# Counting edges of a graph network: fields added on VectorE, unrolled groups over rotating PSUM banks, a ring of eight one-hot buffers, first layer norm inside the count

## The chip, the cores and the metric

The kernel runs on one core of one Trainium2 chip. The metric is the device time of one execution in microseconds (us). The engines are named as in the profile: PE is TensorE (matmul), PEld its weight load, DVE is VectorE, ACT is ScalarE, POOL is GpSimd, SP is SyncE, which here only issues DMAs.

## The reference, cut to what matters

A graph of 625 nodes with 256 features and 20,000 edges passes through four pairs of a graph layer and an expert layer, each behind a layer norm and added to x:

```
edge_index = jnp.stack([src, dst])
x = x + _L0_gnn_ref(_layernorm(x, axis=-1), edge_index, L0_gnn_Wq, ...)
x = x + _L0_ffn_ref(_layernorm(x, axis=-1)[None], L0_ffn_Wg, ...)[0]
...
x = x + _L3_ffn_ref(_layernorm(x, axis=-1)[None], L3_ffn_router_w, ...)[0]
```

Every graph layer sums over the edges. The kernel does not gather by edge: it first counts, for each pair of a destination and a source, how many edges join them, into a 625 x 625 table C. Attention is then computed densely over all pairs, with the logarithm of the count added to the score. The change is in the making of C alone, which stands at the start of the program and is done once.

## The kernel before, in words

**Counting by one-hots.** The edges are laid out on 125 partitions (R), 160 on each. A block is one column: 125 edges, one on each partition. For a block DVE writes two one-hot tiles in 16-bit floats: OHD (625 wide), 1 at the destination of the partition's edge (L1125), and OHS (313 wide), non-zero at the source (L1127). The sources are folded in two: a source in the lower half is marked with 1, one in the upper half with 4096, so that two counts share one 32-bit word (`src_lo`, `src_val`). PE then multiplies: for each of T = 5 tiles of 125 destinations one matmul of OHD's columns with OHS, 125 x 313, added up in PSUM bank t over the blocks of a group (L555). There are 5 groups (GROUPS) of 32 blocks (GROUP); the group loop is a hardware loop (`Fori`) on PE, DVE, ACT and POOL, the loop over its blocks is written out.

**The ring.** The one-hot buffers are a ring of RING = 4. DVE waits for `onehot_free` before it writes a block, PE for `onehot_ready` before it multiplies one.

**After a group.** ACT waits until the last block of the group is done and copies the five banks as int32 to CI, which lies in VS (L893, `counts_free`); the first matmul of the next group on tile t waits for the copy of that tile. In block 8 of the next group (`b == 2 * RING`) DVE takes CI apart into its two 12-bit fields (`unpack`, L1119 and L1120) in LNC. ACT turns these into floats in LNC2 (L890, `converted`), and POOL adds LNC2 to C (L491, `counted`). The first round of this handles zeros that POOL wrote into VS beforehand (L486). Behind the loop DVE unpacks the last group and adds it to C itself (L1142, `count_all`).

**Around it.** DVE first turns the edge numbers into floats (L1087 to L1093), waits for all of POOL's constants, waits for the input X and makes the first layer norm (`normalise("l0g", X, Z)`: statistics L1100 and L1103, variance L1105, a power on POOL at L445, and five scalings L1110), and only then enters the group loop. POOL issues its DMAs, makes the constants (`iota_n`, L412, is the row of node numbers that the one-hots compare with), issues the first layer's weights (`layer_weights(0)`), raises the power, and clears VS and C (L486, L487). Behind the count PE turns Z and projects it, ACT copies C into LNC2 (L944, behind `count_all`) and takes logarithms, and the first attention begins.

Of the kernel before, what the change touches and what calls it, by code (L numbers as in the profile page):

```python
# [13 lines left out]
F16 = mybir.dt.float16  # L14
# [3 lines left out]
ALU = mybir.AluOpType  # L18
ACT = mybir.ActivationFunctionType
AX = mybir.AxisListType  # L20

N, D, EDGES = 625, 256, 20000
R, T = 125, 5
P, KC = 128, D // 128
SPLITS = [(0, 512), (512, N - 512)]
HALF = 313
FIELD = 12
PER_BLOCK, BLOCKS, GROUPS = R, EDGES // R, 5
GROUP = BLOCKS // GROUPS
RING = 4  # L30
NEVER = -1.0e30
# [56 lines left out]
def graph_network(nc, a, out):  # L88
    with ExitStack() as ctx:
# [3 lines left out]
        def sem(name):  # L93
            return ctx.enter_context(nc.semaphore(name))


        X = sb("X", [R, T, D])
        Z = sb("Z", [R, T, D])
        XT = sb("XT", [P, KC, N])
        QT = sb("QT", [P, KC, N])  # L100
        KT = sb("KT", [P, KC, N])
        VS = sb("VS", [R, T, 2 * D])
        HT = sb("HT", [P, 8, N])
        C = sb("C", [R, T, 2 * HALF])
        LNC = sb("LNC", [R, T, 2 * HALF])
        LNC2 = sb("LNC2", [R, T, 2 * HALF])
        CT = sb("CT", [R, T, N])
        WA = [sb(f"WA{s}", [P, 2 * KC * 682]) for s in range(2)]
# [18 lines left out]
        SG = sb("SG", [P, 2, N])  # L127
        OHD = SG[0:R, :, :].bitcast(F16).rearrange("p a (b n) -> p (a b) n", n=N)
        OHS = QT[0:R, :, :].rearrange("p c n -> p (c n)")[:, 0:RING * HALF // 2].bitcast(F16)\
            .rearrange("p (b n) -> p b n", n=HALF)  # L130

# [106 lines left out]
        fields_out = sem("fields_out")  # L238
        converted = sem("converted")
        counted = sem("counted")  # L240
        count_all = sem("count_all")
# [162 lines left out]
        def _(pool):  # L404
            own = Steps(pool, pool_step)
            pool.dma_start(vec[:, :], a["vec"]).then_inc(in_small, 16)
            pool.dma_start(rows[:, :], a["rows"].partition_broadcast(R)).then_inc(in_small, 16)
# [3 lines left out]

            pool.iota(iota_n[:, :], [[1, N + 1]], base=1, channel_multiplier=0, allow_small_or_imprecise_dtypes=True)\  # L412
                .then_inc(consts, 1)
            pool.iota(iota8[:, :, :], [[0, T], [1, EXPERTS]], base=0, channel_multiplier=0,
# [24 lines left out]
            def layer_weights(i):  # L439
                pool.dma_start(GQK[:, :, :, :], a["l0_wqk"][i]).then_inc(in_graph_w, 16)  # L440
                pool.dma_start(GVS[:, :, :], a["l0_wvs"][i]).then_inc(in_graph_w, 16)
# [28 lines left out]
            def two_parts():  # L470
# [3 lines left out]
                for k in range(1, T * HEADS["l2"], 2):  # L474
# [6 lines left out]
                    pool.wait_ge(leaky_done, T * HEADS["l1"] + k // 2 + 1)  # L481

            layer_weights(0)
            pool.wait_ge(consts, 5)
            ln_power("l0g")
            pool.memset(VS[:, :, 0:HALF], 0.0).then_inc(converted, 1)  # L486
            pool.memset(C[:, :, :], 0.0).then_inc(counted, 1)  # L487
            with pool.Fori(0, GROUPS) as g:
                pool.wait_ge(counted, g + 1)
                pool.wait_ge(converted, g + 2)  # L490
                nc.gpsimd.tensor_tensor(C[:, :, :], C[:, :, :], LNC2[:, :, :], ALU.add).then_inc(counted, 1)  # L491
            pool.wait_ge(counted, GROUPS + 1)

            pool.wait_ge(count_copied, 1)
# [29 lines left out]
        def _(pe):  # L524
# [18 lines left out]
            def keep_warm(bank, n):  # L543

                for _ in range(n):
                    pe.matmul(bank, ident[:, :], ident[:, :], start=True, stop=True)  # L546

            pe.sem_inc(onehot_free, RING)
            with pe.Fori(0, GROUPS) as g:
                for b in range(GROUP):  # L550
                    pe.wait_ge(onehot_ready, g * GROUP + (b + 1))
                    for t in range(T):
                        if b == 0:
                            pe.wait_ge(counts_free, g * T + (t + 1))
                        last = pe.matmul(PS[0:R, t, 0:HALF], OHD[:, b % RING, t * R:(t + 1) * R],  # L555
                                         OHS[:, b % RING, :], start=(b == 0), stop=(b == GROUP - 1))
                    last.then_inc(onehot_free, 1)
            pe.wait_ge(consts, 5)
            keep_warm(PS[:, 7, 0:128], 8)
            pe.wait_ge(counts_free, T * GROUPS + T)  # L560

# [320 lines left out]
        def _(act):  # L882
            own = Steps(act, act_step)
            act.sem_inc(h_free, 2)
            act.wait_ge(in_small, 64)
            own.step(act.activation(bq8[:, :], vcol("bq", 0, 6), ACT.Copy, scale=0.125))
            with act.Fori(0, GROUPS) as g:
                act.wait_ge(fields_out, 2 * g + 2)
                act.wait_ge(counted, g + 1)
                act.activation(LNC2[:, :, :], FIELDS, ACT.Copy).then_inc(converted, 1)  # L890
                act.wait_ge(onehot_free, g * GROUP + (GROUP + RING))
                for t in range(T):
                    act.activation(CI[:, t, :], PS[0:R, t, 0:HALF], ACT.Copy).then_inc(counts_free, 1)  # L893

# [184 lines left out]
        def _(dve):  # L1079
            own = Steps(dve, vec_step)  # L1080
            v = nc.vector
            v.sem_inc(y_free, 2)
            v.sem_inc(counts_free, T)

# [9 lines left out]
            own.wait()  # L1094
            dve.wait_ge(consts, 5)

# [16 lines left out]

            dve.wait_ge(in_x, 16)
            normalise("l0g", X, Z)

            def unpack():

                return (v.tensor_scalar(FIELDS[:, :, 0:HALF], CI, 2 ** FIELD - 1, None, ALU.bitwise_and),  # L1119
                        v.tensor_scalar(FIELDS[:, :, HALF:2 * HALF], CI, FIELD, None, ALU.logical_shift_right))  # L1120

            with dve.Fori(0, GROUPS) as g:
                for b in range(GROUP):
                    dve.wait_ge(onehot_free, g * GROUP + (b + 1))
                    v.tensor_scalar(OHD[:, b % RING, :], iota_n[0:R, 0:N], dst_f[:, bass.ds(g * GROUP + b, 1)], None,  # L1125
                                    ALU.is_equal)
                    v.tensor_scalar(OHS[:, b % RING, :], iota_n[0:R, 0:HALF], src_lo[:, bass.ds(g * GROUP + b, 1)],  # L1127
                                    src_val[:, bass.ds(g * GROUP + b, 1)], ALU.is_equal, ALU.mult)\
                     .then_inc(onehot_ready, 1)
                    if b == 2 * RING:  # L1130

                        dve.wait_ge(counts_free, g * T + T)
                        dve.wait_ge(converted, g + 1)
                        for field in unpack():
                            field.then_inc(fields_out, 1)
            dve.wait_ge(counts_free, GROUPS * T + T)
            dve.wait_ge(converted, GROUPS + 1)
            for field in unpack():
                own.step(field)
            dve.wait_ge(counted, GROUPS + 1)  # L1140
            own.wait()
            v.tensor_tensor(C[:, :, :], C[:, :, :], FIELDS, ALU.add).then_inc(count_all, 1)  # L1142
            dve.wait_ge(count_all, 1)
# [606 lines left out]
```

## Time and profile before

| what | us |
|---|---|
| three runs: median (lowest to highest) | 1549.16 (1548.82 to 1560.59) |
| profiled execution: span, first to last instruction | 1547.6 |
| what the median run has beside that span | 1.6 |
| PE busy (share of the span) | 1409.5 (91%) |
| DVE busy | 733.5 (47%) |
| ACT busy | 428.5 (28%) |
| POOL busy | 187.4 (12%) |
| PE, matmuls of the count, L555, x800 | 127.0 |
| DVE, both one-hots, L1127 and L1125, x160 each | 90.2 + 61.4 |

The profile gives the span of the profiled execution and no time of its own beside it; the runs' times hold the span and what lies around it. The busy shares are means over stages with different limits; the count is one stage, from the start to about 199 us.

### The profile page before, as it was taken

How to read it: one execution, taken by the hardware profiler on the slowest of the kernel's cores; microseconds unless marked ns; L12 is line 12 of the kernel's file. 1: busy time of each engine (PE TensorE's matmuls, PEld its weight loads, DVE VectorE, ACT ScalarE, POOL GpSimd, SP SyncE). 2: the span in 40 equal slices, each digit the busy share in tenths (PEclk: the TensorE clock that was granted, in tenths of full speed). 3: DMA queues.
4: the chain of work that ended last, by engine and by line, in shares of the span. 5: the costliest groups of instructions: out<-in, count | busy, mean ns of one | idle time of the engine just before them, and what ended most of it. 6: DMA issues, size and time to landing. Idle time of an engine off the chain costs nothing.

```text
span 1547.6 us, 24940 instructions
## 1 busy us (share of the span) xinstructions
PE 1409.5 (91%) x9017; PEld 1253.4 (81%) x9017; DVE 733.5 (47%) x2057; ACT 428.5 (28%) x978; POOL 187.4 (12%) x143
## 2 busy tenths in 40 slices
PE   2778899999998999998789999999999988899997
PEld 2667757677678999988789999878999776888986
DVE  4988854234245322237972222348653143533432
ACT  0111155334241322213322333246441201111111
POOL 3221100000000000007720000025320010000000
PEclk9989999999999999996788999978557979899998
DMA  3000000000002566600006666100000100445552
GB/s 90 1 0 0 0 28 1 1 27 0 7 1 93 185 213 204 206 26 14 1 1 245 202 208 215 57 1 1 1 1 1 55 15 0 161 171 178 180 179 71
DMA packets 18580, 117.64 MB, mean 76 GB/s; under 512 B 2477, under 2 KB 3457, under 8 KB 7507
## 3 DMA queue, kind: packets, MB, share of 16 engines
q1 hardware_dynamic: 17024, 110.64, 20.7%
q0 software_dynamic: 1488, 6.08, 1.4%
q8 instruction: 44, 0.72, 0.2%
q14 instruction: 24, 0.20, 0.0%
HBM read 116.08 MB, written 0.64 MB: 75 GB/s over the span
## 4 chain that ended last, share of the span: by engine, by line
PE 68%; issue 14%; DVE 13%; ACT 2%; DMA 2%; POOL 1%; SPq 0%; DVEq 0%; POOLq 0%; ACTq 0%
PE PS L752 15%; PE PS L766 11%; PE PS L555 7%; PE PS L546 6%; PE PS L600 5%; PE PS L714 4%; PE PS L730 4%; PE PS L538 4%; PE PS L591 3%; DVE QT L1127 3%; DVE KT L1518 3%; PE PS L719 2%; DVE C L1185 2%; PE PS L582 2%; PE PS L632 1%
## 5 line engine op out<-in xcount | busy, mean ns | idle before, releaser
L752 PE MATMUL PS<-XB,WA 128*128 128x128 f32 (+1 forms) x1904 | 238.1, 284 | 2.7 <-ACT XB L995 1.3
L752 PEld LDWEIGHTS PS<-XB,WA 128*128 128x128 f32 (+1 forms) x1904 | 229.2, 191 | 13.8 <-issue 7.7
L546 PE MATMUL PS<-ident 128*128 128x128 f32 x1320 | 199.9, 311 | 1.7 <-ACT HT L1027 1.7
L546 PEld LDWEIGHTS PS<-ident 128*128 128x128 f32 x1320 | 184.2, 221 | 3.4 <-issue 2.2
L555 PE MATMUL PS<-QT,SG 125*125 125x313 f16 x800 | 127.0, 322 | 64.5 <-DVE QT L1127 62.4
L600 PE MATMUL PS<-VS,PT 125*125 125x64 f32 (+1 forms) x1200 | 179.8, 305 | 0.0
L600 PEld LDWEIGHTS PS<-VS,PT 125*125 125x125 f32 x1200 | 179.7, 234 | 0.0
L555 PEld LDWEIGHTS PS<-QT,SG 125*125 125x125 f16 x800 | 116.2, 149 | 75.1 <-DVE QT L1127 36.3
L766 PE MATMUL PS<-WB,HT 128*128 128x256 f32 x748 | 175.1, 384 | 0.0
L766 PEld LDWEIGHTS PS<-WB,HT 128*128 128x128 f32 x748 | 136.8, 190 | 21.5 <-issue 5.6
L1010 ACT ACTIVATE HT<-PS,WA 128x128 f32<-128x128 f32 x272 | 85.1, 365 | 163.9 <-PE PS L752 163.8
L591 PE MATMUL PS<-ident,C 125*125 125x125 f32 x600 | 111.8, 327 | 17.8 <-ACT PT L923 17.5
L923 ACT ACTIVATE PT<-PS 125x625 f32<-125x625 f32 x120 | 82.5, 688 | 142.5 <-PE PS L591 142.5
L916 ACT ACTIVATE C<-C,nmx 125x625 f32<-125x625 f32 x120 | 97.2, 810 | 87.5 <-DVE nmx L1188 87.5
L591 PEld LDWEIGHTS PS<-ident,C 125*125 125x125 f32 x600 | 93.7, 229 | 26.9 <-ACT C L916 17.3
L1185 DVE CUSTOM_DVE_ANT_0 C<-PS,LNC 125x625 f32<-125x625 f32 x60 | 48.5, 809 | 110.4 <-PE PS L582 110.4
L1458 DVE TENSOR_SCALAR SS<-iota_n,TI 128x625 fp32r<-128x625 f16 x51 | 27.9, 547 | 136.5 <-PE PS L730 136.5
L445 POOL TENSOR_TENSOR RS<-VE,half 125x5 f32<-125x5 f32 x11 | 15.2, 1384 | 631.9 <-DVE VE L1105 631.9
L1127 DVE TENSOR_SCALAR QT<-iota_n,PT 125x313 f16<-125x313 f16 x160 | 90.2, 564 | 0.0
L582 PE MATMUL PS<-KT,QT 64*125 64x512 f32 x240 | 80.2, 454 | 3.2 <-DVE VS L1196 2.2
L582 PEld LDWEIGHTS PS<-KT,QT 64*125 64x125 f32 x240 | 39.8, 184 | 39.2 <-issue 35.0
L730 PE MATMUL PS<-YH,SS 128*125 128x256 f32 x255 | 67.1, 298 | 3.6 <-DVE YL L1416 3.6
(276 smaller groups left out, 1711.9 us busy)
## 6 DMA issues: line engine op xcount, KB each, us to landing
WB<-in_l_w SPq DMA_DIRECT2D x34, 1024.0 KB
WA<-in_l_w SPq DMA_DIRECT2D x17, 1364.0 KB, 5.7
WA<-in_l_w SPq DMA_DIRECT2D x17, 1030.0 KB, 4.9
WA<-in_l_w SPq DMA_DIRECT2D x17, 1028.0 KB, 5.0
WB<-in_l_w SPq DMA_DIRECT2D x17, 640.0 KB
GQK<-in_l_wqk POOLq DMA_DIRECT2D x3, 512.0 KB, 4.1
GVS<-in_l_wvs POOLq DMA_DIRECT2D x3, 512.0 KB, 4.8
rows<-in_rows POOLq DMA_DIRECT2D x1, 1511.7 KB, 10.8
```

Of the source, the lines that this page charges most:

```text
L546: pe.matmul(bank, ident[:, :], ident[:, :], start=True, stop=True)
L555: last = pe.matmul(PS[0:R, t, 0:HALF], OHD[:, b % RING, t * R:(t + 1) * R], OHS[:, b % RING, :], start=(b == 0), stop=(b == GROUP - 1))
L582: last = pe.matmul(H[k % 2][0:R, lo:lo + w], QT[r, h // 2, t * R:(t + 1) * R], KT[r, h // 2, lo:lo + w], start=True, stop=True)
L591: last = pe.transpose(G5[0:R, s, 0:R], PR[:, k % 2, s * R:(s + 1) * R], ident[0:R, 0:R])
L600: last = pe.matmul(Y[t % 2][0:R, h * dh:(h + 1) * dh], PT[:, k % 2, s, :], VS[:, s, h * dh:(h + 1) * dh], start=(s == 0), stop=(s == T - 1))
L730: last = pe.matmul(OUT[t][0:R, :], SS[:, t * R:(t + 1) * R], part[:, :], start=False, stop=False, skip_group_check=True)
L752: last = pe.matmul(HB[j % 2][0:w, k * SLOTS:(k + 1) * SLOTS], WA[s][:, f * n1 + at:f * n1 + at + w], XB[:, s, f, :], start=(f == 0), stop= ...
L766: last = pe.matmul(YB[:, 0:D], HT[0:w, m, 0:SLOTS], WB[s][0:w, m * D:(m + 1) * D], start=(m == 0), stop=(m == len(hid) - 1))
L916: act.activation(PR[:, k % 2, :], SM[:, k % 2, :], ACT.Exp, bias=nmx[:, k % 2:k % 2 + 1], accum_out=den[:, t, h:h + 1]).then_inc(prob, 1)
L923: act.activation(PT[:, k % 2, :, :], G5[0:R, 0:T, 0:R], ACT.Copy).then_inc(probT, 1)
L1010: last = act.activation(HT[:, m, 0:SLOTS], HB[j % 2][:, k * SLOTS:(k + 1) * SLOTS], ACT.Gelu, bias=WA[s][:, 2048 + m:2049 + m])
L1127: v.tensor_scalar(OHS[:, b % RING, :], iota_n[0:R, 0:HALF], src_lo[:, bass.ds(g * GROUP + b, 1)], src_val[:, bass.ds(g * GROUP + b, 1)], A ...
```

## The change

The group loop is written out on all engines. POOL no longer adds: DVE adds the fields of a group, as int32 into the float C, in three parts (tiles 0 and 1, 2 and 3, 4) behind blocks 16, 21 and 26 of the next group, and unpacks behind block 10; ACT's conversion goes. The matmuls of tile t in group g use bank (5g + t) mod 8, and PE waits only for the copy that last read that bank. PE signals every tile of a group (`tile_counted`), so ACT copies each as it is finished. The ring has eight buffers, of even widths 626 and 314 (of which PE reads 625 and 313 columns), in WA[0] and WB[0], which are not yet in use. The layer norm stands behind block 20 of the first group. `iota_n` is POOL's first instruction and has a semaphore of its own; POOL clears C ahead of `layer_weights(0)` and no longer clears VS. Eight matmuls that PE issued behind the last block (`keep_warm`) go.

```diff
-RING = 4
+RING = 8
+WIDE, LOWS = N + 1, HALF + 1
...
-        OHD = SG[0:R, :, :].bitcast(F16).rearrange("p a (b n) -> p (a b) n", n=N)
-        OHS = QT[0:R, :, :].rearrange("p c n -> p (c n)")[:, 0:RING * HALF // 2].bitcast(F16)\
-            .rearrange("p (b n) -> p b n", n=HALF)
+        OHD = WA[0][0:R, 0:RING * WIDE // 2].bitcast(F16).rearrange("p (b n) -> p b n", n=WIDE)
+        OHS = WB[0][0:R, 0:RING * LOWS // 2].bitcast(F16).rearrange("p (b n) -> p b n", n=LOWS)
...
+            pool.iota(iota_n[:, :], [[1, N + 1]], base=1, channel_multiplier=0, allow_small_or_imprecise_dtypes=True)\
+                .then_inc(iota_ready, 1)
             pool.dma_start(vec[:, :], a["vec"]).then_inc(in_small, 16)
...
+            pool.memset(C[:, :, :], 0.0).then_inc(cleared, 1)
             layer_weights(0)
-            pool.wait_ge(consts, 5)
+            pool.wait_ge(consts, 4)
             ln_power("l0g")
-            pool.memset(VS[:, :, 0:HALF], 0.0).then_inc(converted, 1)
-            pool.memset(C[:, :, :], 0.0).then_inc(counted, 1)
-            with pool.Fori(0, GROUPS) as g:
-                pool.wait_ge(counted, g + 1)
-                pool.wait_ge(converted, g + 2)
-                nc.gpsimd.tensor_tensor(C[:, :, :], C[:, :, :], LNC2[:, :, :], ALU.add).then_inc(counted, 1)
-            pool.wait_ge(counted, GROUPS + 1)
...
             pe.sem_inc(onehot_free, RING)
-            with pe.Fori(0, GROUPS) as g:
+            for g in range(GROUPS):
                 for b in range(GROUP):
...
-                        if b == 0:
-                            pe.wait_ge(counts_free, g * T + (t + 1))
-                        last = pe.matmul(PS[0:R, t, 0:HALF], OHD[:, b % RING, t * R:(t + 1) * R],
-                                         OHS[:, b % RING, :], start=(b == 0), stop=(b == GROUP - 1))
+                        k = g * T + t
+                        if b == 0 and k >= 8:
+                            pe.wait_ge(counts_free, k - 7)
+                        last = pe.matmul(PS[0:R, k % 8, 0:HALF], OHD[:, b % RING, t * R:(t + 1) * R],
+                                         OHS[:, b % RING, 0:HALF], start=(b == 0), stop=(b == GROUP - 1))
+                        if b == GROUP - 1 and t < T - 1:
+                            last.then_inc(tile_counted, 1)
                     last.then_inc(onehot_free, 1)
-            pe.wait_ge(consts, 5)
-            keep_warm(PS[:, 7, 0:128], 8)
-            pe.wait_ge(counts_free, T * GROUPS + T)
+            pe.wait_ge(consts, 4)
+            pe.wait_ge(counts_free, T * GROUPS)
...
+            for g in range(GROUPS):
+                if g >= 1:
+                    act.wait_ge(fields_out, 2 * g)
+                for t in range(T):
+                    if t < T - 1:
+                        act.wait_ge(tile_counted, (T - 1) * g + t + 1)
+                    else:
+                        act.wait_ge(onehot_free, GROUP * (g + 1) + RING)
+                    act.activation(CI[:, t, :], PS[0:R, (g * T + t) % 8, 0:HALF], ACT.Copy).then_inc(counts_free, 1)
+
             act.wait_ge(in_small, 64)
             own.step(act.activation(bq8[:, :], vcol("bq", 0, 6), ACT.Copy, scale=0.125))
-            with act.Fori(0, GROUPS) as g:
-                act.wait_ge(fields_out, 2 * g + 2)
-                act.wait_ge(counted, g + 1)
-                act.activation(LNC2[:, :, :], FIELDS, ACT.Copy).then_inc(converted, 1)
-                act.wait_ge(onehot_free, g * GROUP + (GROUP + RING))
-                for t in range(T):
-                    act.activation(CI[:, t, :], PS[0:R, t, 0:HALF], ACT.Copy).then_inc(counts_free, 1)
...
-            dve.wait_ge(in_x, 16)
-            normalise("l0g", X, Z)
...
+            def unpack(g):
+                dve.wait_ge(counts_free, g * T + T)
+                v.tensor_scalar(FIELDS[:, :, 0:HALF], CI, 2 ** FIELD - 1, None, ALU.bitwise_and).then_inc(fields_out, 1)
+                v.tensor_scalar(FIELDS[:, :, HALF:2 * HALF], CI, FIELD, None, ALU.logical_shift_right)\
+                 .then_inc(fields_out, 1)
+
+            def accumulate(g, tiles):
+                dve.wait_ge(fields_out, 2 * g + 2)
+                return v.tensor_tensor(C[:, tiles, :], C[:, tiles, :], FIELDS[:, tiles, :], ALU.add)
+
+            for g in range(GROUPS):
                 for b in range(GROUP):
...
+                    k = g * GROUP + b
+                    dve.wait_ge(onehot_free, k + 1)
+                    v.tensor_scalar(OHD[:, b % RING, :], iota_n[0:R, 0:WIDE], dst_f[:, k:k + 1], None, ALU.is_equal)
+                    v.tensor_scalar(OHS[:, b % RING, :], iota_n[0:R, 0:LOWS], src_lo[:, k:k + 1], src_val[:, k:k + 1],
+                                    ALU.is_equal, ALU.mult).then_inc(onehot_ready, 1)
+                    if g == 0 and b == 20:
+                        dve.wait_ge(in_x, 16)
+                        normalise("l0g", X, Z)
+                    if g >= 1:
+                        if b == 10:
+                            unpack(g - 1)
+                            dve.wait_ge(cleared, 1)
+                        if b in (16, 21, 26):
+                            if g >= 2 or b > 16:
+                                own.wait()
+                            lo = (b - 16) // 5 * 2
+                            own.step(accumulate(g - 1, slice(lo, min(lo + 2, T))))
+            unpack(GROUPS - 1)
+            own.wait()
+            accumulate(GROUPS - 1, slice(0, T)).then_inc(count_all, 1)
             dve.wait_ge(count_all, 1)
```

## Rows read from the trace of the kernel before

**Rows 1.** The chain of waits, 0 to 215 us: start, length, what.

```profile
191.92 1.41 ACT VS L893 x4
193.36 1.14 DVE LNC L1119
...
195.63 3.43 DVE C L1142
199.09 2.82 ACT LNC L944
```

**Rows 2.** The timeline, 0 to 50 us: start, length, engine, line, operation, idle before.

```profile
3.86 0.70 POOL L412 IOTA iota_n<- 128x626 f16 x1
...
5.70 0.24 DVE L1093 TENSOR_SCALAR PT<-PT 125x160 f32<-125x160 f32 x1
...
6.99 0.20 POOL L437 MEMSET ones<- 125x128 f32 x1
...
19.12 1.73 DVE L1100 BATCH_NORM_STATS2 ST<-X 125x6 f32<-125x256 f32 x5 [13.19 <-DMA X<-in_x]
...
22.93 5.41 DVE L1110 TENSOR_SCALAR Z<-X,MV,RS 125x256 f32<-125x256 f32 x5 [1.39 <-POOL RS L445]
24.20 2.70 POOL L487 MEMSET C<- 125x3130 f32 x1
28.26 0.38 DVE L1125 TENSOR_SCALAR SG<-iota_n,PT 125x625 f16<-125x625 f16 x1
...
35.95 1.13 DVE L1119 TENSOR_SCALAR LNC<-VS 125x1565 int32<-125x1565 int32 x1
...
38.04 0.37 DVE L1125 TENSOR_SCALAR SG<-iota_n,PT 125x625 f16<-125x625 f16 x1
...
38.59 0.38 DVE L1125 TENSOR_SCALAR SG<-iota_n,PT 125x625 f16<-125x625 f16 x1
...
40.85 0.39 DVE L1125 TENSOR_SCALAR SG<-iota_n,PT 125x625 f16<-125x625 f16 x1
41.13 6.86 POOL L491 TENSOR_TENSOR C<-C,LNC 125x3130 f32<-125x3130 f32 x1 [14.23 <-ACT LNC L890]
41.14 6.95 DVE L1127 TENSOR_SCALAR QT<-iota_n,PT 125x313 f16<-125x313 f16 x1
```

**Rows 3.** Groups of instructions of DVE: busy us, mean ns, idle before.

```profile
L1127 DVE TENSOR_SCALAR QT<-iota_n,PT 125x313 f16<-125x313 f16 x160 | 90.2, 564 | 0.0
...
L1466 DVE TENSOR_TENSOR LNC<-LNC,KT 125x625 f32<-125x625 f32 x5 | 4.1, 811 | 0.2
```

**Rows 4.** The timeline of DVE, 28 to 60 us, two stretches of it.

```profile
32.08 0.39 DVE L1125 TENSOR_SCALAR SG<-iota_n,PT 125x625 f16<-125x625 f16 x1 [0.65 <-PE PS L555]
...
33.38 0.39 DVE L1125 TENSOR_SCALAR SG<-iota_n,PT 125x625 f16<-125x625 f16 x1 [0.65 <-PE PS L555]
...
56.85 0.38 DVE L1125 TENSOR_SCALAR SG<-iota_n,PT 125x625 f16<-125x625 f16 x1
...
57.52 0.39 DVE L1125 TENSOR_SCALAR SG<-iota_n,PT 125x625 f16<-125x625 f16 x1
```

**Rows 5.** The timeline of PE, 28 to 200 us.

```profile
38.74 3.56 PE L555 MATMUL PS<-QT,SG 125*125 125x313 f16 x25 [0.83 <-DVE QT L1127]
48.15 13.90 PE L555 MATMUL PS<-QT,SG 125*125 125x313 f16 x90 [5.85 <-DVE QT L1127]
...
177.46 14.10 PE L555 MATMUL PS<-QT,SG 125*125 125x313 f16 x90 [5.85 <-DVE QT L1127]
```

**Rows 6.** Windows of 1 us: busy us by engine, then PEclk.

```profile
45.00:46.00 1.00, 0.00 (x0) 0.00 (x0) 1.00 (x1) 0.00 (x0) 1.00 (x1) 0.50 0.00 0
...
50.00:51.00 1.00, 1.00 (x5) 0.87 (x5) 0.54 (x2) 0.00 (x0) 0.00 (x0) 0.50 0.00 0
...
52.00:53.00 1.00, 1.00 (x9) 1.00 (x8) 0.83 (x3) 0.00 (x0) 0.00 (x0) 1.00 0.00 0
```

**Rows 7.** DMA queues, 0 to 40 us: busy tenths in slices of 1 us.

```profile
DMA  0025999999998989433320000000000000000000
```

More of the change, by code:

```diff
@@ L238, in graph_network @@
         fields_out = sem("fields_out")
-        converted = sem("converted")
-        counted = sem("counted")
+        iota_ready = sem("iota_ready")
+        cleared = sem("cleared")
+        tile_counted = sem("tile_counted")
         count_all = sem("count_all")
@@ L409, in _ @@
             pool.dma_start(b2[:, :, :], a["b2"]).then_inc(in_small, 16)
-            pool.iota(iota_n[:, :], [[1, N + 1]], base=1, channel_multiplier=0, allow_small_or_imprecise_dtypes=True)\
-                .then_inc(consts, 1)
             pool.iota(iota8[:, :, :], [[0, T], [1, EXPERTS]], base=0, channel_multiplier=0,
@@ L548, in _ @@
             pe.sem_inc(onehot_free, RING)
-            with pe.Fori(0, GROUPS) as g:
+            for g in range(GROUPS):
                 for b in range(GROUP):
-                    pe.wait_ge(onehot_ready, g * GROUP + (b + 1))
+                    pe.wait_ge(onehot_ready, g * GROUP + b + 1)
                     for t in range(T):
-                        if b == 0:
-                            pe.wait_ge(counts_free, g * T + (t + 1))
-                        last = pe.matmul(PS[0:R, t, 0:HALF], OHD[:, b % RING, t * R:(t + 1) * R],
-                                         OHS[:, b % RING, :], start=(b == 0), stop=(b == GROUP - 1))
+                        k = g * T + t
[5 more added lines that the diff above has]
+                            last.then_inc(tile_counted, 1)
                     last.then_inc(onehot_free, 1)
-            pe.wait_ge(consts, 5)
-            keep_warm(PS[:, 7, 0:128], 8)
-            pe.wait_ge(counts_free, T * GROUPS + T)
+            pe.wait_ge(consts, 4)
+            pe.wait_ge(counts_free, T * GROUPS)
             def turn_counts():
@@ L1082, in _ @@
             v.sem_inc(y_free, 2)
-            v.sem_inc(counts_free, T)
             dve.wait_ge(in_edges, 32)
@@ L1094, in _ @@
             own.wait()
-            dve.wait_ge(consts, 5)
+            dve.wait_ge(iota_ready, 1)
             def normalise(name, src, dst, tiles=T, meanwhile=None):
@@ L1112, in normalise @@
                 last.then_inc(ln_out, 1)
-            dve.wait_ge(in_x, 16)
-            normalise("l0g", X, Z)
[L1117 to L1122, printed above, removed]
-                for b in range(GROUP):
[L1124 to L1140, printed above, removed]
+            def unpack(g):
[3 more added lines that the diff above has]
+                 .then_inc(fields_out, 1)
@@ L1141, in _ @@
+            unpack(GROUPS - 1)
             own.wait()
-            v.tensor_tensor(C[:, :, :], C[:, :, :], FIELDS, ALU.add).then_inc(count_all, 1)
+            accumulate(GROUPS - 1, slice(0, T)).then_inc(count_all, 1)
             dve.wait_ge(count_all, 1)
```

## The prediction

> **What bounds the kernel now.** I first read the chain of waits, to see what the count ends with. Behind the last block come four ACT copies, DVE's two unpackings and DVE's add to C, and only when that ends, at 199.06 us, does ACT copy C; from there the chain runs on into the first attention [rows 1]. Nothing else ends later there, so each microsecond by which the count ends sooner should be a microsecond of the kernel.
>
> Then I read the timeline of the stage. DVE has its edge numbers ready at 5.94 us but sits idle for 13.19 us until X is there, makes the layer norm, and writes the first one-hot only at 28.26. The norm's five scalings took 5.41 us, since the first was held while POOL cleared VS and C; after the clearing ended (26.90) the rest took 1.36 us. In each group DVE is held again: POOL's add to C runs from 41.13 for 6.86 us, and the one-hot beside it takes 6.95 us. The line's 90.2 us are five such instructions and 155 of (90.2 - 5 x 6.95) / 155 = 0.36 us: the holds cost 5 x 6.6 = 33 us in all [rows 2, 3].
>
> Two paces decide the rest. Where DVE isn't held, five blocks start between 38.04 and 40.85: **0.562 us a block** on DVE [rows 2]. Where DVE waits for PE, a block takes 1.30 us at first and **0.67 us** later, PE's five matmuls at half and at full pace [rows 4]. PE idles 5.85 us in each hold, its granted clock falls to 0.50 (1.2 GHz of 2.4), stays there when work resumes, and is back at 1.00 within 4 us. Such a start costs little by itself: 90 matmuls took 13.90 us where 18 x 0.67 is 12.06, so 1.8 us [rows 5, 6]. PE's 160 blocks need 107 us at full clock; the stage takes 163.3, from 28.26 to PE's last matmul at 191.56 [rows 2, 5]. The difference is the holds, the cold starts behind them, the unpackings and the wait for copies between groups.
>
> **The change part by part.** It takes POOL's adds, ACT's conversions and the early wait for X away, and gives DVE the adds. DVE's own work becomes the longest thread, so I add it up, from 5.94:
> - One-hots: 160 x 0.562 = 89.9 us. Widths 626 and 314 instead of 625 and 313 I cost at nothing, and the same pace; the bounds are 0.50 (below that PE is the bound, see the rivals) and 0.67.
> - POOL's clearing of C now stands behind its constants, which end at 7.19, so it runs from about 7.2 to 9.9, beside the first one-hots. A scaling of DVE was held for all of such a clearing [rows 2], so I charge 2.7 us (bounds 0 and 2.7). `iota_n` goes ahead of POOL's four DMA issues and delays them by its 0.70 us; the two weight loads go behind the clearing and start 2.7 us later, at some 10 us. Their first reader is PE behind the count, over 100 us later, and by leaving the DMA queues freer early they can only help X. VS need not be cleared: no cost.
> - Layer norm behind block 20. DVE arrives there at 5.94 + 2.7 + 21 x 0.562 = 20.4 us, X was there at 19.1, so the wait costs nothing; the cover is 1.3 us, and if X came later than 20.4 each microsecond would count. From the first statistic (19.12) to the first scaling (22.93) 3.81 us pass, POOL's power among them, and five scalings without a hold are 1.6 (1.36 us for what was left of five): 5.4 us. While DVE waits for POOL's power, all later one-hots are queued behind it and PE waits for those.
> - Unpacking, four times within the loop: 38.04 - 35.95 = 2.09 us each, 8.4 us.
> - Adds on DVE: 3.43 us for 3130 columns [rows 1] and an add of the same form 0.811 for 625 [rows 3] make 1.045 ns a column and 0.16 us fixed. Parts of 1252, 1252 and 626 columns are 1.47 + 1.47 + 0.81 = 3.75 us; an instruction starts some 0.08 us before the one ahead has ended (one-hots of 0.38 and 0.36 us in 0.562), so 3.5 a group, 14.0 us in four groups (bounds 13 and 15). The waits ahead of them are for work five blocks old and cost nothing.
>
> Sum: 5.94 + 89.9 + 2.7 + 5.4 + 8.4 + 14.0 = **126.3 us** for the last one-hot. This holds if DVE never waits for a free buffer. PE at 0.67 falls behind DVE by 0.16 block per block, so over the at most 20 blocks between two pauses by 3.2, and while cold by some 5 in 5 us; with eight buffers DVE isn't stopped, with four it would be. In each group DVE needs 18.0 + 2.1 + 3.5 = 23.6 us, PE 21.4: PE starves by about 2 us a group, in pieces under 1 us.
>
> The end: behind the last add DVE writes five blocks at 0.562 and PE takes them at 0.67, so PE ends 0.5 + 0.67 + 0.1 behind, at 127.6. Four of ACT's copies take 1.41 us [rows 1], so five 1.76, all behind PE's end until now; with a signal for each tile the first starts when tile 0 is done, four matmuls or 0.54 us before that end, so they end at 127.6 - 0.54 + 0.1 + 1.76 = 128.9. Unpacking and adding the last group is unchanged, 199.06 - 193.36 = 5.7: C is ready at 134.6 instead of 199.06. Between groups PE no longer waits for copies, since three banks are free and each copy runs as its tile ends; in the sum that is nothing, as DVE is the longer thread. The eight warming matmuls ran beside ACT's copies: nothing, as the 1.3 us in which PE now idles is far below the 5.85 behind which the clock fell.
>
> So the gain is 64.4 us. The profiled span is 1547.6, so 1483.2; with the 1.6 us that the median run has beside it, **1485 us**.
>
> One rule of the Trainium skill would make the even widths worth more. Every second buffer of before started off a 4-byte boundary, yet neighbouring one-hots take 0.37 and 0.38 us [rows 2]. The Trainium skill, page "VectorE: DVE Perf Modes", section on mode 2x_1P, asks 4-byte alignment for packed 16-bit reads; by it half the one-hots would become faster and PE would be the bound, as in rival A. Its "Vector Engine (DVE) Microarchitecture Reference", section 5.1, says that alignment makes no difference, and the rows side with that one.
>
> **The rivals.**
> A, **PE becomes the bound**: DVE's pair falls to 0.50 us or less. Then PE's thread counts: start at 6.6, 107.2 for 160 blocks, 1.8 for the cold start, about 1 for the hold, the norm hidden by eight buffers (5.4 us): 116.6, 11 sooner than 127.6, **1474 us**. For: the even widths. Against: the two equal durations.
> B, **DVE is slower beside a warm PE**: at 56.85 to 57.52 the profile shows no idle on DVE in a block of 0.67 [rows 4]; if that is DVE's own pace, 160 x 0.108 = 17.3 us more, **1502 us**. Against: PE worked beside the 0.562 too, from 38.74 on [rows 5].
> C, **the change doesn't start early**: the written-out loops are far more code, and the DMA engines are busy at 8 tenths and more from 4 to 16 us and in part to 21 [rows 7]. If PE's instructions come only when that ends, PE starts at 20.5, DVE stands at eight blocks, and needs 152 x 0.562 + 5.4 + 8.4 + 14.0 = 113.2 more: 133.7 instead of 126.3, **1492 us**. For: that load. Against: DVE and POOL ran written-out code at their pace through it.
> D, **slower than before, by the clock**: PE now starves in every group in small pieces; if that keeps it at 1.2 GHz, 160 x 1.30 = 208 us behind a start at 6.6, PE ends at 214.6 and not at 127.6, 87 later than in my sum, **1572 us**. It decides from the point where the pauses pull the clock down and the work between doesn't bring it back. Against: at half pace PE is the bound and never pauses, and the rows show that unbroken work brings 1.00 back within 4 us.
> The Trainium skill speaks for D: "TensorE: Matmul & The Clock Gate", section on psum-queue depth-cycling, tells of matmul groups that rotate through PSUM banks, where short pauses between groups made the clock swing between its levels. No run shown here rotates banks.
>
> **How the numbers follow.** Forecast 0.70, A 0.10, B 0.09, C 0.07, D 0.04 (0.03 for most of the stage, 0.01 for so much of it that the gain is eaten up). The forecast's own bounds: 2.7 less without the hold and 1 less for the adds, so 1481; 1 more for the adds, 3 for a late X and 2 for cold starts, so 1491. With A and C the range is 1473 to 1496; B and D are left out, 0.13. About 1% is what a measurement of this kernel can tell from no change. Faster 0.96, same 0.01, slower 0.03.
>
> **What would show it.** The first one-hot at about 6 us, one of the first three of about 3 us length, no one-hot of 6.95 us later; pairs at 0.56; the norm near 20 us for 5.4; three adds of 1.47, 1.47 and 0.81 a group; last matmul near 127.6, C ready near 134.6, and everything behind it moved by 64 us and no longer. Wrong I would be if pairs had another pace, if DVE waited for PE often, if PE's clock stayed at 0.50, or if the later stages changed their length.

## The result, and the profile after

The changed kernel takes 1486.95 us (median of four runs, 1480.23 to 1488.21) where the kernel before takes 1549.11 (four runs): a ratio of **0.9574** (95% interval 0.9525 to 0.9623), 62 us. Forecast were 1485 us, in a range of 1473 to 1496. The profiled execution has a span of 1486.2 us, 61.4 less than before.

I read the same views as before, first the chain of waits behind the last block (start, length, what):

```profile
127.15 1.74 ACT VS L890 x5
128.91 1.14 DVE LNC L1116
...
131.19 3.43 DVE C L1123
134.65 2.82 ACT LNC L944
```

These answer to [rows 1]. C is ready at 131.19 + 3.43 = 134.6 us; 134.6 was forecast. From the last group's unpacking to C being ready it takes 5.7 us, as before.

The timeline of the stage (start, length, engine, line, operation, idle before) answers to [rows 2]:

```profile
5.67 0.39 DVE L1129 TENSOR_SCALAR WA<-iota_n,PT 125x626 f16<-125x626 f16 x1
...
6.98 2.88 POOL L484 MEMSET C<- 125x3130 f32 x1
7.13 2.82 DVE L1130 TENSOR_SCALAR WB<-iota_n,PT 125x314 f16<-125x314 f16 x1
...
20.03 1.73 DVE L1099 BATCH_NORM_STATS2 ST<-X 125x6 f32<-125x256 f32 x5
...
23.83 1.71 DVE L1109 TENSOR_SCALAR Z<-X,MV,RS 125x256 f32<-125x256 f32 x5 [1.39 <-POOL RS L446]
25.45 0.38 DVE L1129 TENSOR_SCALAR WA<-iota_n,PT 125x626 f16<-125x626 f16 x1
...
26.02 0.38 DVE L1129 TENSOR_SCALAR WA<-iota_n,PT 125x626 f16<-125x626 f16 x1
...
37.90 1.12 DVE L1116 TENSOR_SCALAR LNC<-VS 125x1565 int32<-125x1565 int32 x1
...
39.98 0.36 DVE L1129 TENSOR_SCALAR WA<-iota_n,PT 125x626 f16<-125x626 f16 x1
...
43.36 1.45 DVE L1123 TENSOR_TENSOR C<-C,LNC 125x1252 f32<-125x1252 f32 x1
```

DVE writes its first one-hot at 5.67 us and not at 28.26. The clearing of C on POOL holds the third block's other one-hot (of the sources) for 2.82 us. The norm starts at 20.03, the next one-hot at 25.45 and the block behind it at 26.02, some 0.565 us later. The two unpacking instructions start at 37.90 and the one-hot behind them at 39.98, and an add of two tiles takes 1.45 us. No one-hot takes 6.95 us any more; the groups of DVE's instructions (busy us, mean ns, idle before) show the new means, beside the 564 ns of [rows 3]:

```profile
L1129 DVE TENSOR_SCALAR WA<-iota_n,PT 125x626 f16<-125x626 f16 x160 | 59.3, 371 | 0.0
L1130 DVE TENSOR_SCALAR WB<-iota_n,PT 125x314 f16<-125x314 f16 x160 | 58.7, 367 | 0.0
L1123 DVE TENSOR_TENSOR C<-C,LNC 125x1252 f32<-125x1252 f32 x8 | 11.6, 1447 | 0.0
...
L1123 DVE TENSOR_TENSOR C<-C,LNC 125x626 f32<-125x626 f32 x4 | 3.2, 793 | 0.0
```

PE's timeline answers to [rows 5]:

```profile
6.39 2.88 PE L551 MATMUL PS<-WB,WA 125*125 125x313 f16 x10 [6.39 <-DVE WB L1130]
10.02 14.75 PE L551 MATMUL PS<-WB,WA 125*125 125x313 f16 x95 [0.75 <-DVE WB L1130]
26.16 18.92 PE L551 MATMUL PS<-WB,WA 125*125 125x313 f16 x140 [1.40 <-DVE WB L1130]
...
120.49 7.10 PE L551 MATMUL PS<-WB,WA 125*125 125x313 f16 x50 [0.64 <-DVE WB L1130]
```

Its last matmul of the count ends at 127.6 us, as forecast. Its longest pause behind the start is 1.40 us at the norm; the pauses of 5.85 us are gone. Its granted clock (the column behind POOL's, in windows of busy us by engine: PE, PEld, DVE, ACT, POOL) reads 1.00 in every window of the stage, of which these are the last two:

```profile
86.00:106.00 20.00, 18.65 (x135) 17.37 (x133) 20.00 (x60) 1.73 (x5) 0.00 (x0) 1.00 0.00 1
106.00:128.00 22.00, 20.25 (x146) 18.80 (x144) 20.24 (x58) 0.85 (x3) 0.00 (x0) 1.00 0.00 1
```

DVE is busy for the whole of the first 20 us, and in the second window for 20.24 us, up to the end of its last one-hot at 126.2; PE is busy for 18.65 of the first: DVE's work is the thread. But 64.4 us were won until C is ready, and 61.4 are left at the end; where 3.0 us went is the last question below.

### The profile page after: what moved, and what is told of

Read it like the earlier page. It is cut to its first block, busy times and chain, and to the rows that moved or that the text cites. A ratio compares the mean times of both kernels' runs of the same rounds, so it can differ in the third digit from the quotient of the medians.

```text
span 1486.2 us, 24182 instructions
## 1 busy us (share of the span) xinstructions
PE 1398.1 (94%) x9001; PEld 1245.7 (84%) x9001; DVE 701.4 (47%) x2067; ACT 414.1 (28%) x973; POOL 152.2 (10%) x137
## 4 chain that ended last, share of the span: by engine, by line
PE 65%; DVE 16%; issue 14%; ACT 2%; POOL 1%; DMA 1%; SPq 0%; POOLq 0%; DVEq 0%; ACTq 0%
PE PS L749 15%; PE PS L763 11%; PE PS L540 7%; PE PS L597 6%; PE PS L711 4%; PE PS L727 4%; PE PS L532 4%; PE PS L588 3%; DVE WA L1129 3%; DVE WB L1130 3%; DVE KT L1523 3%; PE PS L716 2%; DVE C L1190 2%; PE PS L579 2%; PE PS L629 2%
## 5 line engine op out<-in xcount | busy, mean ns | idle before, releaser
L551 PE MATMUL PS<-WB,WA 125*125 125x313 f16 x800 | 114.0, 303 | 13.6 <-DVE WB L1130 13.6
L551 PEld LDWEIGHTS PS<-WB,WA 125*125 125x125 f16 x800 | 107.4, 139 | 19.9 <-DVE WB L1130 18.7
L1523 DVE SCALAR_TENSOR_TENSOR KT<-HT,ED,XT 125x625 f32<-125x625 f32 x40 | 64.5, 1613 | 8.8 <-POOL XT L454 8.1
```

The source lines that it names most:

```text
L551: last = pe.matmul(PS[0:R, k % 8, 0:HALF], OHD[:, b % RING, t * R:(t + 1) * R], OHS[:, b % RING, 0:HALF], start=(b == 0), stop=(b == GROUP ...
L1523: v.scalar_tensor_tensor(SC[k % 2], HT[0:R, h, :], ED[:, t, h:h + 1], SLOPED[k % 2], ALU.add, ALU.max).then_inc(maxed, 1)
```

## The experiments

The theory: in the count DVE's own work is the one thread, and the time at which C is ready is the sum of its pieces. Each kernel below is the changed one with one edit; what I compare is when C is ready (the end of the add of 3130 columns) in one profiled execution of each, 134.6 us in the changed kernel, because the whole time also holds what the later stages do.

**Widths of 625 and 313 again.**

```diff
-WIDE, LOWS = N + 1, HALF + 1
+WIDE, LOWS = N, HALF
```

> The changed kernel with one-hots of 625 and 313 columns again, in the ring of eight. Theory (DVE's own work is the one thread of the count, and the widths cost nothing): pairs at 0.565 us as with even widths, C ready at 134.6 us, within 0.3. Rival (the even widths carry part of the gain, since every second buffer would start off a 4-byte boundary): the one-hots in every second buffer take longer, the mean pair is over 0.60 and C is ready at 140 us or later.

C is ready at 134.5 us. The groups of DVE's one-hots:

```profile
L1129 DVE TENSOR_SCALAR WA<-iota_n,PT 125x625 f16<-125x625 f16 x160 | 59.9, 375 | 0.0
L1130 DVE TENSOR_SCALAR WB<-iota_n,PT 125x313 f16<-125x313 f16 x160 | 59.3, 371 | 0.0
```

Means of 375 and 371 ns stand beside 371 and 367, and undisturbed blocks start 0.56 to 0.57 us apart whichever buffer they write: the even widths carry nothing of the gain. The rule of the Trainium skill ("VectorE: DVE Perf Modes", mode 2x_1P) that asks for 4-byte alignment would make the odd buffers slower, and they aren't; the trace agrees with its "Vector Engine (DVE) Microarchitecture Reference", section 5.1. In which mode these instructions run, no row shows.

**A ring of four.**

```diff
-RING = 8
+RING = 4
```

> The changed kernel with a ring of four. Theory: with four buffers DVE is stopped by PE while PE is cold at the start, and has too little in store when it pauses for the norm, the unpackings and the adds, so that part of each pause is lost twice: C ready at 138.5 to 140.5 us, and idle time of DVE behind PE appears at the one-hots. Rival (eight buffers were not needed, as DVE is slower than PE over a group anyway): C ready at 134.6, within 0.5.

C is ready at 142.3 us, 7.7 later, 1.8 more than my upper end. DVE's timeline shows where it stands behind PE:

```profile
31.45 0.39 DVE L1129 TENSOR_SCALAR WA<-iota_n,PT 125x626 f16<-125x626 f16 x1 [0.65 <-PE PS L551]
...
32.76 0.39 DVE L1129 TENSOR_SCALAR WA<-iota_n,PT 125x626 f16<-125x626 f16 x1 [0.65 <-PE PS L551]
```

Blocks come 1.3 us apart here, behind the norm: PE paused for 4.06 us and started again at half pace (its granted clock reads 0.50 from 27 to 33 us), and DVE, with four buffers, had to wait for it (0.65 us behind PE in these rows). I had counted that for the start only. So eight buffers are worth 7.7 us, some 6 of them in the first 42 blocks.

**The norm in front again.**

```diff
+            dve.wait_ge(in_x, 16)
+            normalise("l0g", X, Z)
...
-                    if g == 0 and b == 20:
-                        dve.wait_ge(in_x, 16)
-                        normalise("l0g", X, Z)
```

> The changed kernel with the layer norm in front of the count again. Theory: the count starts when X has landed (some 19) plus 5.4 us; of the late start the norm itself and the hold by the clearing of C (2.7) no longer stand in the loop: 134.65 + (24.4 - 5.7) - 5.4 - 2.7 = 145 us for C ready, 144 to 146.5. Rival (the early start is worth all of the 22 us by which the first one-hot came sooner): 157 us.

C is ready at 148.1 us, the first one-hot stands at 24.52. The early start is worth 13.5 us, not 22 (the rival falls), yet 1.6 more than the upper end of what I expected. DVE's timeline shows the reason:

```profile
33.57 0.37 DVE L1132 TENSOR_SCALAR WA<-iota_n,PT 125x626 f16<-125x626 f16 x1
...
34.13 0.37 DVE L1132 TENSOR_SCALAR WA<-iota_n,PT 125x626 f16<-125x626 f16 x1
...
34.76 0.38 DVE L1132 TENSOR_SCALAR WA<-iota_n,PT 125x626 f16<-125x626 f16 x1
...
35.43 0.39 DVE L1132 TENSOR_SCALAR WA<-iota_n,PT 125x626 f16<-125x626 f16 x1
```

The starts are 0.56, 0.63 and 0.67 us apart: from 34.76 on the ring is full, and DVE goes at PE's pace.

The same kernel with a ring of thirteen (OHD in HT, `(g * GROUP + b) % RING` for the buffer) tests that:

> The kernel with the norm in front of the count, and a ring of thirteen buffers (the wide one-hots in HT). It came out 2.7 us later than worked out. Theory (PE's cold start lets the ring of eight run full, and DVE then goes at PE's 0.67 us a block until its first pause): with thirteen the pairs stay at 0.565 and C is ready at 145.4 us, within 0.7. Rival (the late start has another price): 148 us again.

C is ready at 147.6 us, but X landed 0.7 us later in this run (norm at 19.79, not 19.09). From the first one-hot to C the run takes 122.3 us, against 123.6 with eight and 120.8 by the sum. The pairs do stay at 0.565. Even with those 0.7 us taken off, C comes later than the 145.4 within 0.7 that I expected. What is left is mostly a wait that I hadn't thought of, in DVE's timeline:

```profile
49.24 0.38 DVE L1133 TENSOR_SCALAR WB<-iota_n,PT 125x314 f16<-125x314 f16 x1
50.82 1.14 DVE L1119 TENSOR_SCALAR LNC<-VS 125x1565 int32<-125x1565 int32 x1 [1.20 <-ACT VS L890]
```

The first unpacking waits 1.20 us for ACT's copies, since PE, thirteen blocks behind, hasn't ended group 0 when DVE is at block 10 of group 1. So the cause of the miss was PE's late and cold start, as the theory has it; a deeper ring moves half of its price into another wait.

**POOL adds again.**

```diff
+                nc.gpsimd.tensor_tensor(C[:, :, :], C[:, :, :], LNC2[:, :, :], ALU.add).then_inc(pool_added, 1)
...
+                    act.activation(LNC2[:, :, :], FIELDS, ACT.Copy).then_inc(converted, 1)
...
-                            own.step(accumulate(g - 1, slice(lo, min(lo + 2, T))))
...
```

> The changed kernel with the adds of the first four groups on POOL again, behind ACT's conversion; all else as changed. Theory (POOL's add holds DVE for its whole length): DVE saves four times 3.5 us of adds and is held four times 6.5, so C is ready 12 us later, at 147 us (145 to 150), with four one-hots of 6.9 us. Rival (the holds cost little, as PE has a store of eight blocks): C ready at 134.6 or earlier, since DVE has 14 us less to do.

C is ready at 152.4 us, 17.8 later; I had expected 147, and 150 at the most. The holds are there, four of them, and their direct price is as expected. In PE's timeline, a group now takes 27.3 to 28.0 us:

```profile
26.29 18.25 PE L559 MATMUL PS<-WB,WA 125*125 125x313 f16 x135 [1.39 <-DVE WB L1141]
50.22 23.95 PE L559 MATMUL PS<-WB,WA 125*125 125x313 f16 x160 [5.67 <-DVE WB L1141]
78.19 23.26 PE L559 MATMUL PS<-WB,WA 125*125 125x313 f16 x160 [4.03 <-DVE WB L1141]
```

PE pauses 4 to 5.7 us in each hold and starts slowly, so 3.8 us a group are lost, 15 in all, where the hold less the adds is 3.0, 12 in all. The rest is in the tail, in DVE's timeline:

```profile
125.84 6.86 DVE L1141 TENSOR_SCALAR WB<-iota_n,PT 125x314 f16<-125x314 f16 x1
...
146.69 1.14 DVE L1127 TENSOR_SCALAR LNC<-VS 125x1565 int32<-125x1565 int32 x1 [5.51 <-ACT VS L901]
```

DVE waits 5.51 us for the last copies where the changed kernel waits 2.67: PE is still behind by a full ring. So a hold of the thread costs its length and then PE's cold start as well, when that comes late enough to stand at the end.

**Five banks again.**

```diff
-                        if b == 0 and k >= 8:
-                            pe.wait_ge(counts_free, k - 7)
-                        last = pe.matmul(PS[0:R, k % 8, 0:HALF], ...
+                        if b == 0 and k >= T:
+                            pe.wait_ge(counts_free, k - 4)
+                        last = pe.matmul(PS[0:R, t, 0:HALF], ...
...
```

> The changed kernel with tile t in bank t again, so that PE's first matmul on a tile waits for the copy of that tile from the group before; ACT still copies each tile as it is finished. Theory (DVE is the one thread of the count): PE waits up to 1.3 us at each of four group boundaries, catches up from the ring, and C is ready at 134.6 to 135.1 us. Rival (the waits for copies were part of what was gained, 1.3 us at four boundaries): 139.5 to 140 us.

C is ready at 134.9 us. Most of the 0.3 us is older than the banks: the norm, ahead of the first matmul that waits for a copy, stands at 20.27 here and not at 20.03. Who waited for whom (us in total, times, longest):

```profile
PE PS L551 <- DVE WB L1130: 10.7, 7, 6.4
...
PEld PS L551 <- ACT VS L890: 2.3, 12, 0.2
```

PE's weight loads wait 2.3 us for copies now, and PE waits less for DVE (10.7 us, 13.6 in the changed kernel): the waits change places, and the thread doesn't notice. The rotation of the banks is worth nothing while DVE is the thread.

**C cleared at once.**

```diff
             pool.iota(iota_n[:, :], ...).then_inc(iota_ready, 1)
+            pool.memset(C[:, :, :], 0.0).then_inc(cleared, 1)
...
-            pool.memset(C[:, :, :], 0.0).then_inc(cleared, 1)
```

> The changed kernel with the clearing of C right behind POOL's first instruction, while DVE still waits for the edges. Theory: the hold of 2.8 us at the third one-hot is gone, but DVE then comes to the norm at 17.5 us and waits there for X until about 19.1, so only 1 us of it is gained: C ready at 133.7 us (133 to 134). Rival (the hold lies on the path in full): 131.9 us. Second rival (PE, cold at the start, stops DVE anyway): 134.6.

C is ready at 133.1 us, so 1.5 of the hold's 2.5 us are gained, about what was expected, but not for my reason. The timeline:

```profile
1.63 2.70 POOL L409 MEMSET C<- 125x3130 f32 x1
...
12.62 0.39 DVE L1129 TENSOR_SCALAR WA<-iota_n,PT 125x626 f16<-125x626 f16 x1
...
13.29 0.39 DVE L1129 TENSOR_SCALAR WA<-iota_n,PT 125x626 f16<-125x626 f16 x1
...
18.54 1.72 DVE L1099 BATCH_NORM_STATS2 ST<-X 125x6 f32<-125x256 f32 x5
```

DVE doesn't wait for X when it comes to the norm at 18.54. It comes there 1 us later than 17.5 because from 12.3 on its blocks are 0.67 us apart: with the hold gone, PE's cold start fills the ring. That is the second rival, in part. With thirteen buffers:

> The kernel that clears C at once, with a ring of thirteen. Theory (only the full ring kept the hold of 2.5 us from being gained whole): DVE reaches the norm near 17.6 us and C is ready at 132.2 us, within 0.5, if X has landed by 17.6; if X lands later, so much later. Rival (the hold isn't worth more than the 1.5 us gained): 133.1.

The norm is at 18.01 and C is ready at 132.6, inside the range: most of what was missing.

**The norm in two parts.** Statistics and variance stay behind block 20, the scalings move behind block 26:

```diff
+                        v.tensor_scalar(VE[:, 0:T], MV[:, :, 1], EPS, None, ALU.add).then_inc(ln_var, 1)
+                    if g == 0 and b == 26:
+                        dve.wait_ge(ln_rstd, LN["l0g"] + 1)
...
```

> The changed kernel with the norm in two parts, statistics and variance behind block 20, the five scalings behind block 26, so that DVE writes one-hots while POOL raises the power. Theory: the 1.4 us in which DVE waits for POOL are gained in full: C ready at 133.2 us. Rival (PE had blocks in store and DVE is stopped by the ring elsewhere): 134.6.

C is ready at 133.9 us. DVE's timeline:

```profile
20.76 1.72 DVE L1135 BATCH_NORM_STATS2 ST<-X 125x6 f32<-125x256 f32 x5
...
23.00 0.17 DVE L1140 TENSOR_SCALAR VE<-MV 125x5 f32<-125x5 f32 x1
23.08 0.38 DVE L1129 TENSOR_SCALAR WA<-iota_n,PT 125x626 f16<-125x626 f16 x1
...
26.47 1.70 DVE L1144 TENSOR_SCALAR Z<-X,MV,RS 125x256 f32<-125x256 f32 x5
```

The one-hot follows the variance at once, so the 1.4 us of waiting for POOL are gone; but DVE came to the norm at 20.76, not 20.03, held at PE's pace by a full ring for the last blocks. Of the 1.4, some 0.7 are left. The other half isn't the edit's: up to the norm this is the changed kernel's code, and in this execution PE left half pace later. Between 14 and 15 us PE starts five matmuls here (first line) and ten in the changed kernel (second):

```profile
14.00:15.00 1.00, 1.00 (x5) 0.90 (x4) 1.00 (x5) 0.00 (x0) 0.00 (x0) 1.00 1.03 264
```

```profile
14.00:15.00 1.00, 1.00 (x10) 1.00 (x9) 1.00 (x5) 0.00 (x0) 0.00 (x0) 1.00 1.02 233
```

From the norm's start on, C is ready 113.1 us later here and 114.6 in the changed kernel: counted so, the 1.4 us are gained in full, as the theory has it. The rival's stop by the ring is real, but it comes ahead of the edit.

**The upper field by ACT.**

```diff
+                        act.activation(FIELDS[:, t, HALF:2 * HALF], PS[0:R, (g * T + t) % 8, 0:HALF], ACT.Copy,
+                                       scale=2.0 ** -FIELD, bias=2.0 ** -13 - 0.5).then_inc(upper_out, 1)
...
-                v.tensor_scalar(FIELDS[:, :, HALF:2 * HALF], CI, FIELD, None, ALU.logical_shift_right)\
...
```

> The changed kernel in which ACT writes the upper field of the first four groups straight from PSUM (scaled by 2 to the -12 and rounded to a whole number) and DVE takes only the lower field out of the copy. Theory: DVE has four times 1.04 us less to do and PE has room for it (21.4 us a group against 22.6): C ready at 130.4 us (130 to 131). Rival (ACT's ten copies at a group's end, 3.5 us instead of 1.8, delay PE's banks and the unpacking): 133 us or later.

C is ready at 130.5 us, as expected. PE's timeline:

```profile
56.77 22.22 PE L553 MATMUL PS<-WB,WA 125*125 125x313 f16 x160 [0.30 <-ACT VS L897]
79.29 22.29 PE L553 MATMUL PS<-WB,WA 125*125 125x313 f16 x160 [0.30 <-ACT VS L897]
```

A group takes 22.5 to 22.6 us and not 23.6, the 1.04 us of one unpacking instruction less. PE now waits 0.30 us for a copy at each group's start, which the thread doesn't feel.

**All three together, and the changed kernel once more,** five runs of each, beside the kernel before:

> The changed kernel with the clearing of C at once, the norm in two parts, and the upper fields by ACT, the three edits together. Theory (they take different pieces out of DVE's one thread): C ready 4.1 + 1.4 + 1.5 = 7 us sooner than at 134.6, at 127.6 (127 to 129), and the kernel some 7 us below the changed one, if the later stages give nothing back. Rival (PE, at 107 us for its blocks behind a cold start, becomes the bound): C ready not before 130.

> The changed kernel once more. Theory (what it loses behind the count hangs on where the clock of PE falls in the later stages, not on the count): C ready at 134.6 us, within 1; the times of its runs spread by several us, and this profile and the first differ behind the first two graph layers, where the granted clock differs. Rival (the 3 us given back are a fixed cost of the change): the span is 1486 within 1, and the lead over the kernel before falls at the same place by the same amount.

With all three C is ready at 127.6 us, as worked out. One by one the edits gave 4.1, 0.7 and 1.5, which is 6.3; together they give 7.0, since the time that DVE loses at PE's pace ahead of the norm, which two of the single runs each paid, is paid once. But the whole kernel isn't the expected 7 us shorter: the ratio is 0.9544 (0.9524 to 0.9564), and that of the changed kernel in the same rounds 0.9573 (0.9547 to 0.9600): medians of 1484.38 and 1485.14 us that the intervals don't tell apart. The five runs spread from 1476.41 to 1486.42 and from 1480.41 to 1493.18. The changed kernel's second profile has C at 134.5 us and a span of 1478.7, 7.5 less than the first with the same count.

To see where, I subtract the start of each DVE instruction from that of the same one before, at a few places named by their time in the kernel before (us by which the kernel is ahead; of the kernel before this is one execution, and its own eleven runs beside these spread from 1544.76 to 1554.15):

```
                        C ready   417   780   800  1181  end
changed                    64.4  64.4  63.8  57.9  57.3  61.4
changed, second profile    64.6  66.1  66.0  66.0  65.9  69.0
five banks                 64.2  64.2  63.9  63.9  63.7  64.4
all three                  71.5  72.7  72.8  66.8  61.8  63.2
clear early, ring of 13    66.5  63.5  61.7  55.8  50.4  52.6
```

The lead of the count is kept or lost mostly in jumps of some 5 or 6 us, at the end of the second graph layer's attention (780 to 800) and in the third's (up to 1181); it changes by up to 3 us ahead of that, and a few us come back behind. Windows of 10 us at the first such place, of the changed kernel and of its second profile:

```profile
720.00:730.00 10.00, 10.00 (x50) 10.00 (x49) 1.72 (x8) 2.29 (x4) 0.00 (x0) 0.50 0.01 2
```

```profile
720.00:730.00 10.00, 9.87 (x90) 9.68 (x89) 5.36 (x21) 1.30 (x3) 1.19 (x1) 1.00 0.01 2
```

The granted clock is 0.50 in one and 1.00 in the other, in the same part of the code. PE's timelines there:

```profile
721.41 2.20 PE L597 MATMUL PS<-VS,PT 125*125 125x64 f32 x10
```

```profile
720.31 1.21 PE L597 MATMUL PS<-VS,PT 125*125 125x64 f32 x10
```

Ten matmuls of one line of the mix take 2.20 us at 1.2 GHz and 1.21 at 2.4. The same later step of DVE, which waits for the last matmuls of that line, again first in the changed kernel and then in its second profile:

```profile
730.61 0.17 DVE L1172 TENSOR_SCALAR rden<-den 125x4 f32<-125x4 f32 x1 [8.71 <-PE PS L597]
```

```profile
723.09 0.17 DVE L1172 TENSOR_SCALAR rden<-den 125x4 f32<-125x4 f32 x1 [3.39 <-PE PS L597]
```

DVE waits 8.71 us for PE in one and 3.39 in the other. In this stretch PE has no slack, so a clock that is down in it costs 5 to 6 us. The five runs of the changed kernel go the same way: their mean granted clock is 0.918 at 1480.41 and 1480.50 us, 0.913 at 1485.14 and 1485.29, and 0.906 at 1493.18.

## Why the prediction was right, point by point

- **What ends the count, and the sum.** Right. The last one-hot is written at 126.2 us (126.3), PE ends at 127.6 (127.6), C is ready at 134.6 (134.6). The terms: start 5.67 (5.94, DVE's edge numbers came sooner), one-hots 160 x 0.565 = 90.4 (89.9), hold 2.82 less the 0.36 that the one-hot takes anyway (2.7), norm 5.42 (5.4), unpackings 4 x 2.08 (8.4), adds 4 x 3.47 = 13.9 (14.0). That these are terms of one sum is shown by the edits for three of them: less unpacking, less waiting in the norm and less hold each came off, and the three together gave 7.0 us. That the whole time came out within 2 us of the forecast tests less: the four runs alone spread over 8 us.
- **The holds by POOL** are the largest of the pieces that I put back one at a time: POOL's adds cost 17.8 us of the 64.4. I priced a hold by its length; the cold start of PE behind it costs more when it stands at the end.
- **The early start** is worth 13.5 us. With the 17.8 and the ring's 7.7 that is 39 us of 64.4, each undone alone. What they cost together, a cold PE and a ring of four behind every hold, no run here takes apart, but the trace of the kernel before gives its size. From its first one-hot to the end of its last 161.4 us pass; DVE's own pace makes 90.0 of them, the five holds 33.0 and five unpackings 10.5. Some 28 us are left in which DVE stood behind PE, 16.2 of them as waits that the profile lists (us in total, times, longest):

```profile
DVE SG L1125 <- PE PS L555: 16.2, 23, 1.5
```

  The same reckoning leaves about 0.1 us in the changed kernel. So the greatest part of the gain is that DVE no longer stands behind PE, more than the 19 us by which the holds exceeded DVE's own adds; how much of it the holds themselves brought about, by letting PE go cold, stays open. My prediction named these waits in its last words on the bound and didn't size them; its sum didn't need them, since it was built from the changed kernel's terms.
- **The ring.** That eight buffers suffice and four don't was right, but it holds only just. It rested on the hold by the clearing of C, which gave PE time at its cold start; without that (norm in front, C cleared at once) DVE runs into PE's pace, and with it too, for the last blocks ahead of the norm, in executions where PE left half pace late. My working missed that 20 blocks at a lead of 0.16 a block and a cold start together make eight. How long the cold start lasts differs between executions: with the same code up to the norm, the norm stands at 19.93 to 20.76 us. I sized it from one start of the kernel before (90 matmuls in 13.90 us); its other four took 14.05 to 15.18.
- **Rotating banks** I costed at nothing: shown. **Even widths** at nothing: shown.
- **Rival A** falls by the equal pairs, **B** too: DVE keeps 0.565 beside a PE at full pace in every group, so 0.67 was PE's pace. **C** falls: PE's first matmul is at 6.39 us, in the middle of the loads. **D** falls: behind the start PE's blocks go at full pace (the last 50 matmuls in 7.10 us, ten blocks), and the granted clock reads 1.00. The Trainium skill ("TensorE: Matmul & The Clock Gate", section on psum-queue depth-cycling) tells of clock swings where matmul groups rotate through banks with short pauses; this stage shows none in the changed kernel, whose matmuls rotate through eight banks with pauses of 0.16 to 1.40 us, so that rule doesn't decide here.
- **Wrong: "everything behind it moved by 64 us and no longer".** At 780 us of before the lead was still 63.8; at the end of that attention 5.9 were lost, and behind it 3.5 net came back. The term that I left out is the clock of PE in the later stages, which differs between executions of one kernel and moves its time by more than the 3 us in question. It is shown by rows at one place, the end of the second graph layer's attention; for the other jumps it is argued. That the 3 us are no fixed cost of the change is shown by the second profile, which keeps 69.0. What decides in which execution the clock falls there stays open: I have no run that sets it.

## What to carry to other kernels

When one engine's own work is the longest thread of a stage, add its pieces up, its holds by others included; an edit to another engine's waits was then worth nothing here, and an edit to this engine its length, up to the point where the next engine's cold start fills the ring between them. Then split the old time the same way: what its pieces don't explain is what the engine waited. An add on POOL that is free by POOL's count isn't free if DVE stands still for it. And when the later stages can lose more than the edit gains, compare at the end of the stage, not at the end of the kernel, and count from the place where the edit first acts: what differs ahead of it is the execution's.

## What the runs showed of the hardware

- The clearing of C on POOL (2.88 us) held DVE's one-hot for 2.82 us, POOL's add for 6.9, though the one-hot reads and writes other tiles. The Trainium skill ("GPSIMD Engine Reference", section 1, Specifications) names SBUF interfaces that GpSimd shares with VectorE, with contention for DVE instructions in a 2-port mode or with two SBUF inputs; the trace agrees that there is contention, and doesn't show the mode.
- At the start of the program the granted clock reads 1.00 while ten matmuls take 2.88 us, half pace: there the column doesn't show the level at which PE works, and the pace has to be read from the blocks.
- PE left half pace at different times in executions whose code was the same until then: between 14 and 15 us it started ten matmuls in the changed kernel, nine with POOL's adds, eight with five banks and five with the norm in two parts.
- One kernel's five runs spread over 13 us; its two profiled executions have spans 7.5 us apart with C ready within 0.1 us.
